# A macaron block (FFN, linear attention, FFN): all four groups of the first FFN in plain fp32, and a new order of steps

**Trace summary.** How to read it: one execution, slowest core, us unless ns; L and a number is a source line. 1 busy time by engine, 2 the same in 40 slices (tenths; PEclk the granted TensorE clock), 3 DMA queues, 4 the chain that set the end, 5 groups by cost and what they waited for, 6 DMA issues and landing times. The chain is left out here.

```text
span 159.7 us, 3896 instructions; the slowest of 8 cores (158.7 to 159.7 us)
## 1 busy us (share of the span) xinstructions
PE 148.0 (93%) x1464; PEld 137.7 (86%) x1464; DVE 112.5 (70%) x253; ACT 83.6 (52%) x165; POOL 56.6 (35%) x75
## 2 busy tenths in 40 slices
PE   7979889999929999999999999999989999799991
PEld 7968679799719999999999988999979988799990
DVE  1369899979994577777495636293885898675682
ACT  3177798988732362226414255219255922668950
POOL 3123778513274001034110046340139005167642
PEclk9999999999985799999999999999999999999999
DMA  3899700000000000000000000000000000000114
GB/s 76 192 302 274 275 2 6 0 0 4 0 0 0 0 4 0 4 0 0 6 0 4 0 2 4 0 0 4 2 4 0 4 2 0 0 4 0 66 53 149
DMA packets 3186, 5.76 MB, mean 36 GB/s; under 512 B 480, under 2 KB 1760, under 8 KB 3168
## 3 DMA queue, kind: packets, MB, share of 16 engines
q1 hardware_dynamic: 3168, 5.52, 11.9%
HBM read 4.47 MB, written 1.05 MB: 35 GB/s over the span
## 5 line engine op out<-in xcount | busy, mean ns | idle before, releaser
L374 POOL TENSOR_TENSOR yl<-yg,yh 128x512 fp32r<-128x512 f32 (+1 forms) x7 | 7.9, 1130 | 22.1 <-ACT yh L570 21.6
L629 DVE BATCH_NORM_STATS2 bn<-X 128x6 f32<-128x256 f32 x24 | 9.2, 418 | 7.3 <-DMA X<-x 5.8
L397 POOL TENSOR_TENSOR ve<-mv,ln_eps 128x2 f32<-128x2 f32 x10 | 2.4, 241 | 30.2 <-DVE mv L635 30.2
L536 ACT ACTIVATE ex_k<-ring 128x512 f32<-128x512 f32 x8 | 4.7, 594 | 13.6 <-PE ring L801 12.1
L553 ACT ACTIVATE gate<-ring,half_b 128x256 f32<-128x256 f32 x16 | 6.5, 468 | 8.5 <-PE ring L801 8.5
L351 POOL TENSOR_TENSOR X<-X,fout 128x512 f32<-128x512 f32 (+1 forms) x6 | 7.2, 1207 | 10.1 <-issue 7.6
L730 DVE TENSOR_TENSOR at<-ps_qk,dmask 128x512 f32<-128x512 f32 x16 | 10.2, 681 | 0.6 <-PE ps_qk L932 0.5
L399 POOL TENSOR_TENSOR rs<-ve,m_half 128x2 f32<-128x2 f32 x12 | 9.1, 757 | 3.6 <-DVE ve L639 2.9
L410 POOL TENSOR_TENSOR Sd<-S,power 128x260 f32<-128x260 f32 x6 | 4.2, 694 | 17.5 <-DVE S L745 9.0
L709 DVE SCALAR_TENSOR_TENSOR phi_k<-ring,ex_k 128x512 f32<-128x512 f32 x8 | 5.5, 685 | 5.8 <-ACT ex_k L540 5.7
L825 PE MATMUL ps_num<-blank 128*128 128x128 f32 x52 | 8.5, 340 | 1.1 <-DVE blank L585 1.1
(11 more groups left out here) (141 smaller groups left out, 455.7 us busy)
## 6 DMA issues: line engine op xcount, KB each, us to landing
out<-X SPq DMA_DIRECT2D x8, 128.0 KB, 1.9
X<-x SPq DMA_DIRECT2D x3, 256.0 KB, 7.5
phi_k<-w_k SPq DMA_DIRECT2D x1, 512.0 KB, 8.6
phi_q<-w_q SPq DMA_DIRECT2D x1, 512.0 KB, 9.3
qd<-w_v SPq DMA_DIRECT2D x1, 512.0 KB, 11.3
gate<-w_g SPq DMA_DIRECT2D x1, 512.0 KB, 11.8
at<-w_o SPq DMA_DIRECT2D x1, 512.0 KB, 12.4
X<-x SPq DMA_DIRECT2D x2, 128.0 KB, 2.6
```

What stands on the lines that cost most here:

```text
L374: eng.tensor_tensor(yl[c % 2][:, d, :], yg[:, d, :], yh[c % 2][:, d, :].bitcast(F32), ALU.subtract).then_inc(s_yl, worth(half))
L536: act.activation(ex[m][:, :, :], tile(m, i)[:, :].rearrange("p (d t) -> p d t", d=2), ACT.Relu, scale=-1.0).then_inc(s_neg[m], 1)
L629: last = dve.bn_stats(bn[:, at_, z, :], X[:, Z * g + z, :])
```

**Starting point.**

- time, median of 3 runs: 161.53 us (161.29 to 161.68)
- profiled execution: 161.52 us
- its span, slowest core (all: 158.7 to 159.7): 159.7 us
- TensorE (PE) busy: 148.0 us, 93%
- VectorE (DVE) busy: 112.5 us, 70%
- ScalarE (ACT) busy: 83.6 us, 52%
- GpSimd (POOL) busy: 56.6 us, 35%
- granted TensorE clock, mean by core: 0.976 to 0.989

**Computes.**

```python
def ffn(x, W_r, W_k, W_v, mu_r, mu_k):          # x: [8, 1024, 256]
    x_prev = concatenate([zeros, x[:, :-1]], axis=1)
    xr = mu_r * x + (1 - mu_r) * x_prev
    xk = mu_k * x + (1 - mu_k) * x_prev
    return sigmoid(xr @ W_r.T) * (square(relu(xk @ W_k.T)) @ W_v.T)

def attn(x, ...):                                # 8 heads of 64
    q, k, v = elu(x @ W_Q.T) + 1, elu(x @ W_K.T) + 1, x @ W_V.T
    # per token t: S = gamma*S + k v^T; z = gamma*z + k; out = (q S) / (q z + 1e-6)
    return (out * sigmoid(x @ W_g.T + b)) @ W_O.T

x = x + 0.5 * ffn(layernorm(x))
x = x + attn(layernorm(x))
x = x + 0.5 * ffn(layernorm(x))
```

**Modification.** DIRECT goes from 2 to 4, so groups 2 and 3 of the first FFN (three products each) run direct too. Their high copies and low subtractions are gone. The high and low parts of the FFN weights are then first needed by the second FFN, and are made later. Some layer norms (norm 2, 3 and 4 to 6, b_norm 0 to 2) run on ScalarE in place of VectorE. The lists of all four engines are reordered. TensorE's list has fewer warming products at the start and three at the end. The beginnings of the lists, down to the second half of the decay mask (mask:1):

```diff
-DIRECT = 2
+DIRECT = 4
 PE_ORDER = """
-warm:1 warm:1 warm:11 warm:3 turn:0 warm:10 ffn_k:0a ffn_k:0b turn:1 ffn_r:0 ffn_v:0a ffn_v:0b turn:2 ffn_k:1 ffn_r:1
-ffn_k:2 ffn_v:1 b_turn:0 turn:3 ffn_r:2 q:0 v:0 v:1 q:1 ffn_v:2 b_turn:1 k:0 k:1 q:2 k:2 v:2 k_turn:0 scores:0 k:3
-ffn_k:3 g:0 q:3 g:1 state:0 numer:0 scores:1 ffn_r:3 y_turn:0 k_turn:1 b_turn:2 k_turn:2 scores:2 numer:1 state:1 g:2
+warm:1 warm:11 warm:10 turn:0 warm:1 ffn_k:0a ffn_k:0b ffn_r:0 turn:1 ffn_v:0a ffn_v:0b ffn_k:1 turn:2 ffn_r:1
+ffn_v:1 ffn_k:2 ffn_r:2 b_turn:0 ffn_v:2 turn:3 k:0 q:0 ffn_k:3 ffn_r:3 q:1 v:0 v:1 b_turn:1 k:1 q:2 k:2 scores:0 k:3
+g:0 k_turn:0 g:1 q:3 numer:0 state:0 scores:1 ffn_v:3 y_turn:0 v:2 k_turn:1 g:2 b_turn:2 v:3 numer:1 scores:2 state:1
...
 DVE_ORDER = """
-x_low:0 b_stats:1 mix_k:3 b_moments:1 mix_r:3 square_low:2 b_norm:1 q_phi:0 w_low:k q_phi:1 mask:0 ffn_out:2 x_low:1
-mix_r_low:3 k_phi:0 powers:0 k_phi:1 mask:1 q_phi:2 b_stats:2 k_phi:2 k_decay:0 b_moments:2 k_phi:3 square:3 b_norm:2
-w_low:o masked:0 q_phi:3 outputs:0 s_add:0 masked:1 k_decay:1 q_decay:1 gated:0 x_low:2 k_decay:2 outputs:1 s_add:1
+gammas:0 b_moments:0 ffn_out:1 mix_r:2 square:2 w_low:k w_low:q x_low:0 ffn_out:2 mix_k:3 mix_r:3 b_stats:1 q_phi:0
+b_moments:1 k_phi:0 square:3 w_low:v q_phi:1 residual:2 b_stats:2 b_moments:2 x_low:1 k_phi:1 mask:0 k_phi:2 q_phi:2
+mask:1 w_low:o k_phi:3 masked:0 k_decay:0 powers:0 q_phi:3 outputs:0 s_add:0 masked:1 ffn_out:3 gated:0 b_stats:3
...
 POOL_ORDER = """
-rstd:0 rstd:1 rstd:2 w_low:q rstd:3 w_low:fk b_rstd:0 mix_r_low:2 residual:1 b_rstd:1 w_low:fv residual:2 mix_k_low:3
-w_low:g b_rstd:2 q_decay:0 s_decay:1 s_decay:2 residual:3 b_rstd:3 y_low:1 y_low:2 q_decay:5 y_low:3 s_decay:3
+rstd:0 rstd:1 rstd:2 residual:0a residual:0b rstd:3 b_rstd:0 residual:1 b_rstd:1 w_low:g q_decay:0 b_rstd:2
+residual:3 q_decay:1 b_rstd:3 s_decay:1 y_low:0 q_decay:2 y_low:1 s_decay:2 q_decay:3 q_decay:4 q_decay:5 y_low:2
...
 ACT_ORDER = """
-turned:2 decays:0 prev_k:2 prev_r:2 relu:1 mix_k_high:2 square:1 ffn_gate:1 w_high:v mix_r_high:2 relu:2 w_high:fv
-square:2 turned:3 x_high:0 prev_k:3 ffn_gate:2 prev_r:3 square_high:2 q_neg:0 q_exp:0 values:0 w_high:k values:1
-q_neg:1 mix_r_high:3 q_exp:1 w_high:o x_high:1 k_neg:0 w_high:g k_exp:0 k_neg:1 k_exp:1 mix_k_high:3 q_neg:2 q_exp:2
+decays:0 rests:0 turned:0 prev_k:0 prev_r:0 relu:0a square:0a relu:0b turned:1 prev_k:1 ffn_gate:0 prev_r:1 norm:2
+w_high:q relu:1 turned:2 prev_k:2 w_high:k ffn_gate:1 prev_r:2 w_high:fv w_high:o b_norm:0 relu:2 w_high:g norm:3
+x_high:0 ffn_gate:2 turned:3 prev_k:3 prev_r:3 k_neg:0 q_neg:0 k_exp:0 q_exp:0 w_high:v relu:3 w_high:fk b_norm:1
+q_neg:1 q_exp:1 ffn_gate:3 x_high:1 values:0 k_neg:1 values:1 k_exp:1 q_neg:2 k_neg:2 k_exp:2 q_exp:2 k_neg:3 k_exp:3
...
```

More of the change, by code:

```diff
@@ L22 @@
 DEN_EPS = 1e-6
-DIRECT = 2
+DIRECT = 4
 PE_ORDER = """
-warm:1 warm:1 warm:11 warm:3 turn:0 warm:10 ffn_k:0a ffn_k:0b turn:1 ffn_r:0 ffn_v:0a ffn_v:0b turn:2 ffn_k:1 ffn_r:1
-ffn_k:2 ffn_v:1 b_turn:0 turn:3 ffn_r:2 q:0 v:0 v:1 q:1 ffn_v:2 b_turn:1 k:0 k:1 q:2 k:2 v:2 k_turn:0 scores:0 k:3
-ffn_k:3 g:0 q:3 g:1 state:0 numer:0 scores:1 ffn_r:3 y_turn:0 k_turn:1 b_turn:2 k_turn:2 scores:2 numer:1 state:1 g:2
-ffn_v:3 g:3 v:3 q:4 q:5 y_turn:1 scores:3 numer:2 state:2 project:0 v:4 project:1 k:4 b_turn:3 y_turn:2 numer:3 g:4
@@ new lines @@
+ffn_v:1 ffn_k:2 ffn_r:2 b_turn:0 ffn_v:2 turn:3 k:0 q:0 ffn_k:3 ffn_r:3 q:1 v:0 v:1 b_turn:1 k:1 q:2 k:2 scores:0 k:3
+g:0 k_turn:0 g:1 q:3 numer:0 state:0 scores:1 ffn_v:3 y_turn:0 v:2 k_turn:1 g:2 b_turn:2 v:3 numer:1 scores:2 state:1
+k:4 y_turn:1 g:3 k_turn:2 v:4 k_turn:3 q:4 b_turn:3 v:5 k:5 q:5 g:4 scores:3 numer:2 state:2 project:0 y_turn:2 k:6
+k_turn:4 project:1 state:3 scores:4 numer:3 state:4 q:6 g:5 k:7 q:7 project:2 y_turn:3 scores:5 numer:4 k_turn:5 v:6
+turn:4 k_turn:6 project:3 y_turn:4 scores:6 numer:5 state:5 g:6 y_turn:5 project:4 g:7 scores:7 numer:6 state:6
@@ L37 @@
+turn:5 project:5 y_turn:6 v:7 numer:7 ffn_k:4 y_turn:7 turn:6 project:6 ffn_r:4 project:7 ffn_k:5 ffn_v:4 ffn_r:5
+turn:7 ffn_k:6 ffn_v:5 ffn_r:6 ffn_k:7a ffn_k:7b ffn_v:6 ffn_r:7 ffn_v:7a ffn_v:7b warm:3
 """
 ACT_ORDER = """
-rests:0 turned:0 w_high:fk prev_k:0 prev_r:0 w_high:fr relu:0a relu:0b turned:1 prev_k:1 prev_r:1 w_high:q ffn_gate:0
-turned:2 decays:0 prev_k:2 prev_r:2 relu:1 mix_k_high:2 square:1 ffn_gate:1 w_high:v mix_r_high:2 relu:2 w_high:fv
-square:2 turned:3 x_high:0 prev_k:3 ffn_gate:2 prev_r:3 square_high:2 q_neg:0 q_exp:0 values:0 w_high:k values:1
@@ new lines @@
+w_high:q relu:1 turned:2 prev_k:2 w_high:k ffn_gate:1 prev_r:2 w_high:fv w_high:o b_norm:0 relu:2 w_high:g norm:3
+x_high:0 ffn_gate:2 turned:3 prev_k:3 prev_r:3 k_neg:0 q_neg:0 k_exp:0 q_exp:0 w_high:v relu:3 w_high:fk b_norm:1
+q_neg:1 q_exp:1 ffn_gate:3 x_high:1 values:0 k_neg:1 values:1 k_exp:1 q_neg:2 k_neg:2 k_exp:2 q_exp:2 k_neg:3 k_exp:3
+gates:0 q_neg:3 q_exp:3 gates:1 values:2 b_norm:2 y_high:0 x_high:2 values:3 gates:2 k_neg:4 k_exp:4 gates:3 values:4
+x_high:3 q_neg:4 q_exp:4 y_high:1 k_neg:5 q_neg:5 gates:4 k_exp:5 q_exp:5 values:5 w_high:fr k_neg:6 y_high:2 k_exp:6
@@ new lines @@
+q_neg:6 q_exp:6 gates:5 k_neg:7 q_neg:7 k_exp:7 q_exp:7 norm:4 y_high:3 values:6 turned:4 prev_k:4 prev_r:4 y_high:4
+gates:6 y_high:5 mix_k_high:4 mix_r_high:4 norm:5 gates:7 turned:5 prev_k:5 prev_r:5 values:7 y_high:6 mix_k_high:5
+mix_r_high:5 norm:6 relu:4 turned:6 y_high:7a prev_r:6 prev_k:6 y_high:7b mix_k_high:6 square_high:4 mix_r_high:6
+ffn_gate:4 relu:5 square:5 square_high:5 ffn_gate:5 turned:7 prev_k:7 prev_r:7 mix_k_high:7a relu:6 mix_r_high:7a
+mix_k_high:7b ffn_gate:6 square_high:6 relu:7a square:7a mix_r_high:7b relu:7b square_high:7a square:7b
@@ L51 @@
+square_high:7b ffn_gate:7
 """
 DVE_ORDER = """
-stats:0a stats:0b moments:0 norm:0a norm:0b stats:1 mix_k:0a moments:1 mix_k:0b mix_r:0a mix_r:0b norm:1 square:0a
-stats:2 moments:2 w_low:fr square:0b mix_k:1 norm:2 mix_r:1 stats:3 ffn_out:0a ffn_out:0b moments:3 residual:0a
-residual:0b b_stats:0a mix_k:2 b_stats:0b b_moments:0 mix_k_low:2 mix_r:2 norm:3 b_norm:0 w_low:v ffn_out:1 gammas:0
-x_low:0 b_stats:1 mix_k:3 b_moments:1 mix_r:3 square_low:2 b_norm:1 q_phi:0 w_low:k q_phi:1 mask:0 ffn_out:2 x_low:1
@@ L57 @@
-mix_r_low:3 k_phi:0 powers:0 k_phi:1 mask:1 q_phi:2 b_stats:2 k_phi:2 k_decay:0 b_moments:2 k_phi:3 square:3 b_norm:2
-w_low:o masked:0 q_phi:3 outputs:0 s_add:0 masked:1 k_decay:1 q_decay:1 gated:0 x_low:2 k_decay:2 outputs:1 s_add:1
-square_low:3 q_decay:2 ffn_out:3 b_stats:3 b_moments:3 masked:2 y_low:0 q_decay:3 gated:1 q_phi:4 q_phi:5 q_decay:4
-outputs:2 s_add:2 b_norm:3 b_residual:0 masked:3 b_residual:1 gated:2 k_phi:4 x_low:3 stats:4 outputs:3 k_phi:5
-gated:3 k_decay:3 k_decay:4 moments:4 k_phi:6 b_residual:2 s_add:3 k_decay:5 s_add:4 norm:4 q_phi:6 b_residual:3
@@ L62 @@
[L62 to L66, removed]
@@ L67 @@
-ffn_out:7b residual:7b
+stats:0a stats:0b moments:0 norm:0a norm:0b mix_k:0a mix_k:0b mix_r:0a stats:1 mix_r:0b moments:1 norm:1 stats:2
+square:0b moments:2 mix_k:1 ffn_out:0a ffn_out:0b mix_r:1 stats:3 moments:3 b_stats:0a b_stats:0b square:1 mix_k:2
+gammas:0 b_moments:0 ffn_out:1 mix_r:2 square:2 w_low:k w_low:q x_low:0 ffn_out:2 mix_k:3 mix_r:3 b_stats:1 q_phi:0
+b_moments:1 k_phi:0 square:3 w_low:v q_phi:1 residual:2 b_stats:2 b_moments:2 x_low:1 k_phi:1 mask:0 k_phi:2 q_phi:2
+mask:1 w_low:o k_phi:3 masked:0 k_decay:0 powers:0 q_phi:3 outputs:0 s_add:0 masked:1 ffn_out:3 gated:0 b_stats:3
@@ new lines @@
+k_decay:1 b_moments:3 x_low:2 outputs:1 masked:2 s_add:1 b_norm:3 gated:1 k_phi:4 k_decay:2 k_decay:3 x_low:3 q_phi:4
+q_phi:5 k_phi:5 outputs:2 s_add:2 b_residual:0 masked:3 gated:2 b_residual:1 k_decay:4 k_phi:6 s_add:3 stats:4
+outputs:3 masked:4 q_phi:6 s_add:4 q_phi:7 moments:4 k_phi:7 gated:3 outputs:4 b_residual:2 k_decay:5 masked:5
+w_low:fk gated:4 k_decay:6 mix_k:4 mix_r:4 outputs:5 b_residual:3 s_add:5 stats:5 gated:5 masked:6 b_residual:4
+mix_r_low:4 moments:5 outputs:6 s_add:6 masked:7 b_residual:5 gated:6 stats:6 mix_k:5 moments:6 mix_r:5 outputs:7
@@ L68 @@
+mix_k_low:5 gated:7a square:4 gated:7b b_residual:6 stats:7a mix_k:6 mix_r:6 b_residual:7 stats:7b moments:7
+square_low:4 norm:7a norm:7b mix_k_low:6 ffn_out:4 mix_r_low:6 mix_k:7a mix_k:7b mix_r:7a ffn_out:5 mix_r:7b square:6
+square_low:6 residual:5 ffn_out:6 square_low:7a square_low:7b residual:6 ffn_out:7a ffn_out:7b residual:7b
 """
 POOL_ORDER = """
-rstd:0 rstd:1 rstd:2 w_low:q rstd:3 w_low:fk b_rstd:0 mix_r_low:2 residual:1 b_rstd:1 w_low:fv residual:2 mix_k_low:3
-w_low:g b_rstd:2 q_decay:0 s_decay:1 s_decay:2 residual:3 b_rstd:3 y_low:1 y_low:2 q_decay:5 y_low:3 s_decay:3
@@ L72 @@
-s_decay:4 rstd:4 q_decay:6 s_decay:5 rstd:5 mix_k_low:4 y_low:4 q_decay:7 mix_r_low:4 s_decay:6 rstd:6 y_low:6
-y_low:7a y_low:7b mix_k_low:6 rstd:7 square_low:5 mix_r_low:6 residual:4 mix_k_low:7b square_low:6 residual:6
-residual:7a
```

(5 more changed lines are left out.)

**Outcome.** Faster: a run takes 2.5% less time than it did.

| | before | after |
|---|---|---|
| time, median | 161.41 us (4 runs) | 157.15 us (4 runs) |
| ratio to before | | 0.9745 (0.9717 to 0.9773) |
| profiled execution | 161.52 us | 157.02 us |
| its span, slowest core | 159.7 us | 155.1 us |
| spans of all cores | 158.7 to 159.7 us | 153.9 to 155.1 us |

The kernel is 2.5% faster. One of the four executions after took 173.3 us, with two cores at a granted clock of 0.83; executions of this slower kind are left out of the ratios here.

What follows compares the result with a forecast made beforehand. TensorE was taken to bound the kernel, busy 148.0 of 159.7 us. 161.5 - 3.2 (wait) - 2.9 (low clock) + 1.8 (plain fp32) = 157.2 us, plus 0.7 for new gaps: 157.9 us, eight times in ten between 155.9 and 161.8.

Steps and rivals of the forecast that it cites:

- The cause: At the second decay mask half: GpSimd's subtractions lengthen VectorE's four scans to 4.50 us; with GpSimd quiet, 1.4 us.
- The slack behind the masks: Behind the mask scans: 3.3 us until phi is done against about 3.3 us of ready TensorE products; wait nearly closes.
- The price of the wait: At the second decay mask half: TensorE's phi_q wait goes, minus 3.2 us, and the low clock after it, minus 2.9.
- the clock stays up, minus 2.9 us: After the phi_q wait: TensorE no longer runs 6 us at granted clock 0.52, which costs about 2.9 us of work.
- The price of plain fp32: First FFN, groups 2 and 3: six products at 1.82 us in place of 1.50 us add 1.8 us on TensorE.
- The reordering: Whole order of the engines' lists: 0.7 us added for small new gaps, the end being a chain through all engines.
- The way to the other side: Behind the mask scans: wl_o and phi still hold TensorE some 3 us, clock falls, fp32 adds 1.8: 163.3 us; slower 0.17.

**Why the prediction was right.**

**The cause.** The prediction was that GpSimd's subtractions hold VectorE's scan of the decay mask in the kernel before, that TensorE's 3.19 us wait and its low clock behind it come from that, and that the new lists keep GpSimd quiet there. This is the main cause of the measured 4.3 us (161.41 to 157.15 us), shown from both sides. The kernel before with one wait added, so that GpSimd starts its subtractions only when the masks are done, took 156.83 us. The kernel after with two useless subtractions put beside the masks took 162.50 us. In the first the four scans took 1.36 us, in the second about 4.57 us, against 4.50 us in the kernel before.

**The slack behind the masks.** The prediction counted 3.3 us of VectorE work behind the start of the scan against 3.3 us of products at hand, and so a wait that nearly closes. In the kernel after that phi_k ends at 53.85 us and the product starts at 54.05 us, with no wait shown. Right, with about 0.3 us to spare: when the scans grew by 3.2 us, TensorE's wait was 2.9 us.

**The price of the wait: 6.1 us predicted, 4.6 us measured.** The prediction took 3.2 us off for the wait and 2.9 us for the low clock behind it. Taking only the disturbance away brought 161.4 to 156.8 us. The wait was sized right: 3.14 us of TensorE's time went with it, on every core. The term that was mis-sized is "the clock stays up, minus 2.9 us". It was worked out from one core, the slowest, as 6 us at a granted clock of 0.52. The seven fp32r passes behind the wait took 4.73 to 6.06 us before and 3.4 us with the masks quiet, so the low clock had cost 1.3 to 2.7 us, 2.6 us on that slowest core and 1.9 us on average. And 0.4 us of the gain was lost again right behind, where a faster TensorE takes longer over its next products, 0.30 us of it in a wait for VectorE's masked scores. Between the same two scores products the cores gained 4.1 to 5.3 us, 4.6 us on average, and none 6.1 us. The slowest core's span went from 159.7 to 155.0 us. With the masks quiet all mean clocks are at 0.994 or above, and the cores still enter this stretch between 43.05 and 44.12 us and end between 153.8 and 155.0 us, so the slowest is no longer the one with the lowest clock. Why they differ was not traced.

**The price of plain fp32: +1.8 us predicted, +0.4 us measured,** with intervals that overlap. With all four groups direct in the old order the kernel took 157.2 us, against 156.8 us for two direct groups with quiet masks. The product itself does cost about what was forecast, 1.73 us from start to next start against 1.44 us for three fp32r passes that wait for nothing. The prediction counted that product and no waits. Split products bring waits for their high parts. On core 0, from the first FFN product to the first scores product took 32.77 us with two groups direct and 32.78 us with four (10.28 to 43.05 us, and 11.03 to 43.81 us), though three of the products between are direct only in the second; in the first, TensorE waited 0.41 us for one high copy alone. Group 3 does cost: from the first scores product to the last, core 0 took 74.28 us with two groups direct and 74.82 us with four. But then 1.0 us came back by luck, in the second FFN: a GpSimd subtraction (for the low part of attention's gated output) had held VectorE's normalisation there, which took 1.73 us, and with four groups direct the two no longer met and it took 0.74 us. The measured 0.4 us holds this gain, which is read from the traces and was not tested by a run of its own.

**The reordering, +0.7 us allowed, about 0 measured.** All four groups direct in the old order took 157.21 us and the full change 157.15 us. In the profiled executions the new order starts worse: its first FFN product waits 2.16 us for its mixed input, where the old order waited 0.51 us (core 0), and a later one up to 1.02 us. TensorE's last FFN product starts 1.0 us later on average over the cores (150.5 against 149.5 us). What follows it to the end of the span is 0.9 us shorter (4.0 against 4.8 us). The two nearly cancel.

**The sum.** The forecast, 157.9 us, lies 0.75 us above the 157.15 us measured. It took 1.5 us too much off for the wait and the clock; it added 1.4 us too much for plain fp32 and 0.8 us too much for the new order, and started 0.1 us too high. The errors cancel in large part: the direction and the cause were right, the closeness of the number is partly luck. The way to the other side, that the low part of the output weights and the phi behind the scan still hold TensorE for 3 us, did not come, since the scans were short.

**What to carry to other kernels.**

When an instruction on VectorE takes three times as long as the same instruction elsewhere, look at what GpSimd does in the same microseconds before looking at the instruction. If it is GpSimd's work that holds it, one wait that moves GpSimd's work behind it can give as much as a rewrite of the arithmetic and of four schedules: here 4.6 us against 4.3 us. Then look for further places: here a second one, worth 1.0 us, stood in the second FFN. Price a wait of TensorE twice, for the wait and for the clock behind it, and read the second from the passes on every core and not from the slowest core's granted clock alone: 2.9 us was counted, 1.3 to 2.7 us was there.

**What the runs showed of the hardware.**

**VectorE and GpSimd hold each other.** The scans, which read two tensors in SBUF, took 1.36 us with GpSimd idle and 4.50 to 4.57 us beside two subtractions of 1.4 and 2.4 us. In the kernel before the four were 415, 1435, 2497 and 392 ns long. The first had begun as GpSimd's began. The 1435 and the 2497 ns one ended about 0.3 us after GpSimd's first and second subtraction, and the fourth came when GpSimd was free. So a scan is held until GpSimd's instruction is over, not slowed by a share. The four scans of the powers took 2.56 us in place of 1.36 us beside one GpSimd subtraction of 2.40 us. An instruction that reads only one large tensor in SBUF can be held as well: the normalisation of 128x256 elements took 1.40 us in place of 0.41 us beside a GpSimd subtraction of 1.29 us, and ended 0.15 us after it. It goes the other way too: a GpSimd operation on 128x2 elements that otherwise takes 0.20 us took 1.23 us in the kernel after, and ended as VectorE's subtraction for wl_v did. The phi operations, which read PSUM and one tensor in SBUF, stay at 0.66 to 0.69 us beside GpSimd's subtractions too.

The Trainium skill, "SBUF — State Buffer", section "Who interferes with whom", says that a VectorE instruction with two SBUF inputs contends with a GpSimd instruction that reads SBUF, that the ports they share are an exclusive lock, and that the order of issue decides who blocks. The traces here agree in three places: the masks, the powers, and the small GpSimd operation beside the subtraction for wl_v.

**The clock after a wait is not the same on all cores.** In the kernel before, all eight cores waited 3.2 us at the masks and had a granted clock of 0.52 to 0.79 from 48 to 54 us. After the same wait of 2.9 us, with the masks disturbed in the kernel after, it fell to its lower level (0.50, 1.2 GHz) on core 0 and stayed at 1.00 (2.4 GHz) on core 7. In the kernel after, a wait of 2.16 us near the start was followed by a clock of 0.59 from 12 to 16 us on core 3 and of 1.00 on core 1. In the profiled execution the four cores with that early fall (mean clock 0.988 or 0.989) end at 154.8 us on average and the other four at 154.15 us. The windows, core 3 first and core 1 in the second fence:

```profile
12.00:16.00 4.00, 4.00 (x12) 3.27 (x12) 2.85 (x11) 1.19 (x3) 0.89 (x2) 0.59 1.04 345
```

```profile
12.00:16.00 4.00, 3.82 (x20) 3.11 (x19) 2.85 (x11) 1.19 (x3) 0.89 (x2) 1.00 0.98 323
```

The Trainium skill, "TensorE: Matmul & The Clock Gate", section "What's actually happening", gives the two levels and says that being idle brings the lower one. The traces agree on the levels; that a shorter wait can bring the fall on one core while a longer one spares another is what the runs here add to it in numbers.

What stays open: whether the new order without its wait of 2.16 us for the first mix_k would be faster than 157.15 us. It was not tried.
